# Keys and values projected ahead of the queries, two query projections among the first maxima, and the routed tiles normed and scattered in two halves

## The edit

In both projection stages keys and values of a batch are projected ahead of the queries, each with a semaphore of its own for its weights; the queries of the third and fourth batch are projected between the score tiles of the first maxima. ScalarE makes the middle parts that VectorE made. x of layer 0 is normed in two halves; for layer 1 the tiles that are not routed are normed within the last expert tiles, into other buffers, and the first context and two weights are loaded while the experts run. The routing arithmetic moves from the first projection stage to the last two groups of the first attention. The routed tiles are normed in two halves, with an inverse square root by Newton steps on VectorE, and scattered from another buffer. Combining takes two operations per tile where it took three.

```diff
+        k32 = KSt[:, :].bitcast(F32)
+        CT_NEXT = k32[:, 2048:3072].rearrange("p (c t) -> p c t", c=KC)
+        AW_NEXT = k32[:, 3072:4096].rearrange("p (c n) -> p c n", c=2 * KC)
...
+        XN_REST = [OT[:, :, :].rearrange("p q t -> p (q t)").rearrange("p (i n) -> p i n", i=TB),
+                   VS[:, :, :, :, :].rearrange("p g t h d -> p (g t h d)")[:, 0:TB * D].rearrange("p (i n) -> p i n", i=TB)]
+        XN_MOE = k32[:, 0:ROUTED * D].rearrange("p (i n) -> p i n", i=ROUTED)
...
+        def context(layer, p):
+            b = ORDER[layer][p]
+            return CT_NEXT if layer and p == 0 else CT[:, :, b * S:(b + 1) * S]
...
+        def normed(layer, p):
+            return XN_REST[p] if layer and p < 2 else XN[:, TB * ORDER[layer][p]:TB * ORDER[layer][p] + TB, :]
...
+            load_x(0)
+            load_x(1)
+            load_weight(sp, 0, 0, awq_in)
+            load_x(2)
+            load_x(3)
...
+            load_biases(sp, 1)
+            sp.dma_start(TGBO[:, :], io["attn_bvo"][1, 1].partition_broadcast(P)).then_inc(ab_in, 16)
+            load_weight(sp, 1, 1, awk_in)
+            load_context(sp, 1, 0)
+            load_weight(sp, 1, 2, awv_in)
...
-                    load_layer(sp, 1)
+                    load_context(sp, 1, 1)
+                    load_weight(sp, 1, 0, awq_in)
+                    load_context(sp, 1, 2)
+                    load_context(sp, 1, 3)
...
+            def low_part(layer, kind, p):
+                for c in range(KC):
+                    j = slot(kind, c)
+                    gp.wait_ge(mid_done, made(layer, kind, p, c) + 1)
+                    gp.tensor_tensor(part_of(j, 2), RB[:, c, :], part_of(j, 1), ALU.subtract).then_inc(lo_done, 1)
             def prep(layer):
-                for n in range(B * layer, B * layer + B):
-                    for j in range(4):
-                        gp.wait_ge(mid_done, 4 * n + j + 1)
-                        gp.tensor_tensor(part_of(j, 2), RB[:, j % 2, :], part_of(j, 1),
-                                         ALU.subtract).then_inc(lo_done, 1)
-                        if layer and n < B + 2:
-                            gather(TB * (n - B) + j)
...
-            gp.wait_ge(routed, 1)
+            gp.wait_ge(placed, 1)
             gp.wait_ge(zeroed, 16)
             for i in range(ROUTED):
-                gp.wait_ge(xn_ready, NORM_BASE["moe"] + i + 1)
+                gp.wait_ge(xn_ready, NORM_BASE["moe0"] + i + 1)
                 for k in range(TOPK):
                     gp.indirect_dma_start(out=xs_dram[:, :],
                                           out_offset=bass.IndirectOffsetOnAxis(ap=pos_i[:, k, i:i + 1], axis=0),
-                                          in_=XN[:, i, :], in_offset=None).then_inc(scattered, 16)
+                                          in_=XN_MOE[:, i, :], in_offset=None).then_inc(scattered, 16)
...
+            def high_parts(layer, kind, p):
+                for c in range(KC):
+                    act.wait_ge(qk_done, made(layer, kind, p, c) + 1)
+                    wait(act, part_out[slot(kind, c)], 32 * (B * layer + p))
+                    act.activation(part_of(slot(kind, c), 0), qk_bank(kind, p, c), ACT.Identity,
+                                   bias=bias_of(kind, c)).then_inc(hi_done, 1)
+                for c in range(KC):
+                    act.wait_ge(r_done, made(layer, kind, p, c) + 1)
+                    act.activation(part_of(slot(kind, c), 1), RB[:, c, :], ACT.Copy).then_inc(mid_done, 1)
...
+            def copy_xnt(layer, p):
+                for c in range(KC):
+                    act.wait_ge(tr_done, KC * (B * layer + p) + c + 1)
+                    if p > 0:
+                        act.wait_ge(qk_done, made(layer, "q", p - 1, KC - 1) + 1)
+                    act.activation(XNT[:, c, :], bank(c), ACT.Copy).then_inc(xnt_evac, 1)
+            def prep(layer):
+                act.wait_ge(ab_in, AB_IN[layer])
+                high_parts(layer, "k", 0)
+                if layer == 0:
+                    norm("first0")
+                high_parts(layer, "k", 1)
+                copy_xnt(layer, 0)
+                high_parts(layer, "q", 0)
+                if layer == 0:
+                    norm("first1")
+                    act.wait_ge(gates_in, 16)
+                    act.activation(tg[:, :], gates[:, :], ACT.Tanh).then_inc(tg_ready, 1)
+                high_parts(layer, "k", 2)
+                copy_xnt(layer, 1)
+                high_parts(layer, "q", 1)
+                if layer:
+                    norm("back0")
+                high_parts(layer, "k", 3)
+                copy_xnt(layer, 2)
+                high_parts(layer, "q", 2)
+                if layer:
+                    norm("back1")
+                copy_xnt(layer, 3)
+                high_parts(layer, "q", 3)
+                act.activation(table[:, :], zrow[:, 0:1], ACT.Exp)
...
+            def root_norm(name):
+                cols = norm_cols(name)
+                tiles = NORM_TILES[name]
+                for i in tiles:
+                    last = dve.bn_aggr(mv[:, i, :], stats[:, i, :])
+                link(dve, last)
+                link(dve, dve.tensor_scalar(ve[:, cols], mv[:, tiles[0]:tiles[-1] + 1, 1], EPS, None, ALU.add))
+                link(dve, dve.tensor_scalar(guess[:, cols], ve[:, cols].bitcast(I32), 1, None, ALU.arith_shift_right))
+                link(dve, dve.tensor_scalar(guess[:, cols], guess[:, cols], -1.0, ROOT_BITS, ALU.mult, ALU.add))
+                root = guess[:, cols].bitcast(F32)
+                for _ in range(3):
+                    link(dve, dve.scalar_tensor_tensor(nw1[:, cols], root, -0.5, root, ALU.mult, ALU.mult))
+                    link(dve, dve.tensor_tensor(nw2[:, cols], nw1[:, cols], ve[:, cols], ALU.mult))
+                    link(dve, dve.scalar_tensor_tensor(rstd[:, cols], nw2[:, cols], 1.5, root, ALU.add, ALU.mult))
+                    root = rstd[:, cols]
+            def moe_writes(name):
+                for i in NORM_TILES[name]:
+                    dve.tensor_scalar(XN_MOE[:, i, :], X[:, i, :], mv[:, i, 0:1], rstd[:, i:i + 1],
+                                      ALU.subtract, ALU.mult).then_inc(xn_ready, 1)
...
+            def rest_of(layer, kind, p, c):
+                at = made(layer, kind, p, c)
+                dve.wait_ge(hi_done, at + 1)
+                wait(dve, lo_done, at - 1)
+                dve.scalar_tensor_tensor(RB[:, c, :], qk_bank(kind, p, c), bias_of(kind, c), part_of(slot(kind, c), 0),
+                                         ALU.add, ALU.subtract).then_inc(r_done, 1)
+            def rests(layer, kind, p):
+                rest_of(layer, kind, p, 0)
+                rest_of(layer, kind, p, 1)
...
+            def norm_writes(name, layer, p, tiles):
+                link(dve, norm_rstd(name))
+                for i in tiles:
+                    dve.tensor_scalar(normed(layer, p + (i - tiles[0]) // TB)[:, (i - tiles[0]) % TB, :], X[:, i, :],
+                                      mv[:, i, 0:1], rstd[:, i:i + 1], ALU.subtract, ALU.mult).then_inc(xn_ready, 1)
...
+            def prep_first():
+                rests(0, "k", 0)
+                norm_var("first0")
+                route_ranks()
+                take_values(0, 0)
+                norm_writes("first0", 0, 0, NORM_TILES["first0"])
+                rests(0, "k", 1)
+                take_values(0, 1)
+                link(dve, norm_stats(NORM_TILES["first1"], "first1"))
+                norm_var("first1")
+                rests(0, "q", 0)
+                rests(0, "k", 2)
+                take_values(0, 2)
+                norm_writes("first1", 0, 2, NORM_TILES["first1"])
+                rests(0, "q", 1)
+                rests(0, "k", 3)
+                take_values(0, 3)
+                dve.wait_ge(v_taken, 8)
+                dve.memset(PV, 0.0).then_inc(pv_zero, 1)
+                maxima(0, 0, range(6))
+                rest_of(0, "q", 2, 0)
+                maxima(0, 0, range(6, 10))
+                rest_of(0, "q", 2, 1)
+                maxima(0, 0, range(10, 16))
+                rest_of(0, "q", 3, 0)
+                maxima(0, 1, range(4))
+                rest_of(0, "q", 3, 1)
+                maxima(0, 1, range(4, 16))
+            def prep_second():
+                rests(1, "k", 0)
+                take_values(1, 0)
+                rests(1, "k", 1)
+                take_values(1, 1)
+                rests(1, "q", 0)
+                rests(1, "k", 2)
+                take_values(1, 2)
+                combine(0)
+                combine(1)
+                rests(1, "q", 1)
+                combine(2)
+                combine(3)
+                dve.wait_ge(combined, TB)
+                link(dve, norm_stats(NORM_TILES["back0"], "back0"))
+                norm_var("back0")
+                rests(1, "k", 3)
+                norm_writes("back0", 1, 2, NORM_TILES["back0"])
+                take_values(1, 3)
```

(174 more changed lines are left out.)

290 lines of the change are left out of this document (151 added, 139 removed).

## The computation

```python
def _L0_xattn_ref(query, key, value, W_q, W_k, W_v, W_o):
    Q, K, V = proj(query, W_q), proj(key, W_k), proj(value, W_v)
    scores = jnp.einsum('bhqd,bhkd->bhqk', Q, K) / jnp.sqrt(jnp.float32(D_K))
    out = jnp.einsum('bhqk,bhkd->bhqd', jax.nn.softmax(scores, axis=-1), V)
    return out.transpose(0, 2, 1, 3).reshape(B, S, D_MODEL) @ W_o.T

def _L0_ffn_ref(x, scores, expert_weights, expert_indices, w1, w2, bias):
    order = jnp.argsort(flat_idx)
    tok = order // top_k
    xs = xf[tok]
    h = jax.nn.gelu(jax.lax.ragged_dot(xs, w1, tokens_per_expert), approximate=False)
    ys = jax.lax.ragged_dot(h, w2, tokens_per_expert) * flat_w[order][:, None]
    return jnp.zeros_like(xf).at[tok].add(ys).reshape(sl, bs, hs) + bias

x = x + jnp.tanh(g_xattn[0]) * _L0_xattn_ref(_layernorm(x), ctx_1024, ctx_1024, ...)
x = x + jnp.tanh(g_ffn[0]) * _L0_ffn_ref(_layernorm(x), ...)      # tokens of the first two batches
x = x + jnp.tanh(g_xattn[1]) * _L1_xattn_ref(_layernorm(x), ctx_1024, ctx_1024, ...)
x = x + jnp.tanh(g_ffn[1]) * _L1_ffn_ref(_layernorm(x), ...)
```

## The kernel as it stood

| | us |
|---|---|
| time before, median of 3 (lowest to highest) | 996.72 (995.42 to 997.26) |
| profiled execution, its own time | 995.76 |
| its span | 994.1 |
| PE, DVE, ACT, POOL busy | 878.8 (88%), 653.5 (66%), 479.7 (48%), 168.6 (17%) |

### Profiler output for the unedited kernel

How to read it: one execution, slowest core, us unless ns; L and a number is a source line. 1 busy time by engine, 2 the same in 40 slices (tenths; PEclk the granted TensorE clock), 3 DMA queues, 4 the chain that set the end, 5 groups by cost and what they waited for, 6 DMA issues and landing times.

```text
span 994.1 us, 13572 instructions
## 1 busy us (share of the span) xinstructions
PE 878.8 (88%) x4064; PEld 433.4 (44%) x4065; DVE 653.5 (66%) x1260; ACT 479.7 (48%) x625; POOL 168.6 (17%) x269
## 2 busy tenths in 40 slices
PE   4989999999983999999987779999999969995088
PEld 2542333333351666666654413333333554442077
DVE  5988888888450222222259887888888368688942
ACT  1232777777751111112122216777777666497750
POOL 3330111111118000000028212200001704000000
PEclk9895999999996999999999758999999999998589
DMA  7494746665435010111057891343430000000001
GB/s 230 133 282 81 203 118 161 166 170 145 129 106 175 22 32 32 37 33 35 27 166 229 193 225 39 80 88 82 83 80 8 1 1 0 1 0 0 0 33 53
DMA packets 71259, 91.44 MB, mean 92 GB/s; under 512 B 25894, under 2 KB 56870, under 8 KB 71206
## 3 DMA queue, kind: packets, MB, share of 16 engines
q1 hardware_dynamic: 62844, 67.38, 27.2%
q0 software_dynamic: 5584, 19.93, 6.2%
q10 hardware_dynamic: 2784, 3.54, 1.1%
HBM read 62.99 MB, written 27.44 MB: 91 GB/s over the span
## 4 chain that ended last, share of the span: by engine, by line
PE 77%; DVE 12%; issue 3%; DMA 3%; ACT 2%; POOL 1%; SPq 0%; DVEq 0%; POOLq 0%; ACTq 0%
PE PS L1433 12%; PE PS L1465 12%; PE PS L1454 11%; PE PS L1637 8%; PE PS L1615 8%; PE PS L1704 7%; PE PS L1722 4%; PE PS L1408 3%; PE PS L1571 3%; DVE MX L1078 2%; PE PS L1626 2%; DMA X<-in_x 2%; PE PS L1479 1%; DVE cmx L1344 1%; DMA BIG<-MR 1%
## 5 line engine op out<-in xcount | busy, mean ns | idle before, releaser
L1078 DVE TENSOR_REDUCE MX<-PS 128x1 f32<-128x512 f32 x512 | 320.1, 683 | 43.8 <-PE PS L1433 42.2
L780 ACT ACTIVATE Pt<-PS 128x1024 f32<-128x1024 f32 x256 | 248.6, 1021 | 113.7 <-PE PS L1454 113.7
L1433 PE MATMUL PS<-KSt,BIG 96*128 96x512 bf16 x512 | 189.3, 416 | 9.2 <-DVE PS L1101 5.3
L1454 PE MATMUL PS<-BIG,KSt 99*128 99x512 bf16 x512 | 153.5, 386 | 1.1 <-DMA BIG<-MR 1.1
L1465 PE MATMUL PS<-Pt,VS 128*17 128x512 f32 x1024 | 136.4, 598 | 0.0
L1433 PEld LDWEIGHTS PS<-KSt,BIG 96*128 96x128 bf16 x512 | 41.0, 99 | 163.9 <-DVE MX L1078 108.0
L1170 DVE COPY Pt<-PS 128x512 f32<-128x512 f32 x46 | 29.7, 686 | 87.0 <-PE PS L1626 87.0
L1637 PE MATMUL PS<-BIG,Pt 128*128 x368 | 84.2, 382 | 1.1 <-DVE Pt L1170 1.0
L1615 PE MATMUL PS<-BIG,KSt 128*128 x184 | 84.1, 600 | 0.6 <-DVE KSt L1175 0.4
L1704 PE MATMUL PS<-KSt,BIG 128*128 128x512 f32 x192 | 83.2, 593 | 1.6 <-DVE KSt L1267 0.9
L1454 PEld LDWEIGHTS PS<-BIG,KSt 99*128 99x128 bf16 x512 | 50.4, 99 | 56.2 <-issue 3.6
(11 more groups left out here) (169 smaller groups left out, 1000.8 us busy)
## 6 DMA issues: line engine op xcount, KB each, us to landing
qk_parts<-BIG SPq DMA_DIRECT2D x64, 192.0 KB
BIG<-in_w POOLq DMA_DIRECT2D x12, 1024.0 KB, 5.9
BIG<-qk_parts SPq DMA_DIRECT2D x32, 192.0 KB, 3.3
KSt<-qk_parts SPq DMA_DIRECT2D x32, 192.0 KB, 3.8
v_rows<-BIG SPq DMA_DIRECT2D x8, 544.0 KB
VS<-v_rows SPq DMA_DIRECT2D x32, 136.0 KB, 2.9
BIG<-qk_parts SPq DMA_DIRECT2D x32, 128.0 KB, 3.9
KSt<-qk_parts SPq DMA_DIRECT2D x32, 128.0 KB, 4.0
```

Of the source, the lines that this page charges most:

```text
L780: act.activation(PP[:, 2 * (kc % 2) + half, :, :].rearrange("p h t -> p (h t)"), ST[half], ACT.Exp, scale=DK ** -0.5).then_inc(exp_done, 1)
L1078: dve.tensor_reduce(MX[:, g % 2, i % TB, i // TB:i // TB + 1], ring(i), AX.X, ALU.max, negate=True).then_inc(max_taken, 1)
L1433: pe.matmul(ring(i), QS[0:ROWS, g, h, qc * P:(qc + 1) * P], KS[0:ROWS, g, h, :], start=True, stop=True).then_inc(max_done, 1)
L1454: last = pe.matmul(ST[half][:, i * S:(i + 1) * S], KS[0:ROWS + PARTS, g, h, kc * P:(kc + 1) * P], QS[0:ROWS + PARTS, g, h, :], start=True, ...
```

## Forecast, written ahead of the run

TensorE was taken as busy nearly all the time in attention loops and expert tiles, so only the seams gain: 9 + 10 + 11 - 2 = 28 us, to 969 us, range 960 to 980, with 0.94 for faster.

## Measured

New time over old: 0.9739, so faster.

| | us |
|---|---|
| before, median of 4 (lowest to highest) | 996.07 (995.36 to 997.26) |
| after, median of 4 | 970.27 (968.67 to 971.64) |
| ratio, 95% interval | 0.9739 (0.972 to 0.9759) |
| span of the profiled execution, before and after | 994.1, 969.7 |

What follows compares the result with a forecast made beforehand.

Steps and rivals of the forecast that it cites:

- Layer 0: forecast 9 us: Layer 0's projection stage and first maxima: 9 us gained in all.
- the first term: Layer 0, ahead of the first maximum: it should come at about 56 us instead of 70.
- 5 us given back among the maxima: Layer 0's first maxima: part given back to four VectorE remainders of 0.74 us and 8 us more TensorE work.
- the middle parts' move from VectorE to ScalarE: Layer 0's projection stage: VectorE loses these copies, one reason for the first maximum at 56 us instead of 70.
- the way to lose: Both first maxima: stores and reloads, not engines, set them, so they stay and loops move back; about 1004 us, slower 0.03.
- Between attention and experts: forecast 11 less 2: TensorE's 13.4 us wait for gathered rows: about 11 us go, against perhaps 2 us for added small operations.
- clause about late weights: Between attention and experts: about 11 us go unless the last expert weights land later.
- The 2 us that it charged for routing and two chains of small operations: Last updates of layer 0: routing and two short chains now lie among them, costing perhaps 2 us.
- Layer 1: forecast 10 us: Layer 1's projection stage and first maxima: 10 us gained, with the first maximum near 550 us instead of 576.6.
- the waits for normed tiles would go: Projection stages: 15.1 us of transposes waiting for normed tiles; layer 1's second-half norm moves into the last expert tiles.
- the price of VectorE's added work, about 12 us: Layer 1's first maxima: four remainders, four combines of 1.67 us and a norm added on VectorE, about 12 us.

## Looking back

### Why the sum came out right while its terms did not

**The main cause.** The 26 us (996.07 to 970.27 us, ratio 0.9739, interval 0.972 to 0.9759) come from the order of the work at three seams: the two projection stages and the passage from attention to the experts. The largest single piece is that the last two query projections of a layer lie among the first maxima. With all queries projected ahead of the first score tile again, and all else as changed, the kernel took 985.8 us, 16 us more by the ratios. With only the first queries put back ahead of the second batch's keys and values it took 977.1 us, 7 us more. With only the routed tiles normed and scattered in one piece it took 976.6 us, 7 us more. These add up to 30 us, over the 26: they are prices of undoing, not shares. Some 4 of the 16 us are a wait for stores that the kernel before had only in pieces of 2.5 us at most. Not tested is what the change does early for layer 1 (context and weights loaded, and half the tiles normed, while the experts run); its worth is read from the traces alone.

**Layer 0: forecast 9 us, measured 13.5 (the loop starts at 76.1 us instead of 89.6).** The mechanism held: keys and values fill the time in which the norms run. The step that failed is the size of the first term. The prediction put the first maximum at 56 us, and it came at 50.3 instead of 70.4. The parts can be read from the two timelines: 7.9 us of projections and transposes moved behind it (3.43 + 3.43 + 1.04); 4.5 us of waiting for normed tiles gone; the first projection starts at 8.0 instead of 12.0 us, because it no longer stands behind two small matmuls of the routing that waited for VectorE until 11.2 us; a wait of 2.7 us for a bank of TensorE's output that VectorE clears and one of 0.7 us for the transposed x are gone; and 2.8 us because the matmuls behind the old wait ran slow (9.81 us for sixteen instructions that take 7.03 us at the full clock; the granted clock was 0.82 from 20 to 30 us and 0.84 from 30 to 40 us, and is 1.00 there now). Less 2.0 us of new small waits and a slower first projection that is 20.6 us, against 20.1 measured. The prediction named the first two only; it had 14 us for the whole, and 5 us given back among the maxima where 6.6 were. With the first queries put back ahead, the wait and the slow matmuls came back together, 4.1 and 1.7 us, and the loop started 5.9 us later.

**VectorE's relief carried nothing that the runs resolve.** The prediction named the middle parts' move from VectorE to ScalarE as a reason for layer 0's gain. With the middle parts made by VectorE again the kernel took 970.2 us (ratio 0.9749 against 0.9739, 1 us with an uncertainty of about 2), although VectorE was then busy for 19.1 of 20 us from 30 to 50 us. It had been busy for 18.5 of these 20 us in the kernel before, which looked like a second limit. It was not: the first score tile came at 50.1 us with the copies and at 50.3 without them, TensorE being busy for 18.6 and 19.7 of these 20 us.

**Interleaving hides stores too.** The prediction took the crowded stores and reloads only as the way to lose. With all queries ahead of the first score tile, ScalarE stood for 7.9 us in layer 0 because the parts of the third batch's queries were not stored yet, with the DMA engines at a busy share above 1.0. With a second buffer for the parts that wait went and the kernel took 981.2 instead of 985.8 us. So some 4 of the 16 us are hidden stores. The wait itself is not gone in the changed kernel, where ScalarE still stands for 5.4 us ahead of 65.3 us, but VectorE has maxima to take and stands for only 2.5. The other 12 us belong to the order alone; the traces show 6.2 us of them in layer 0 and 4.6 in layer 1. That they are VectorE's 32 maxima, 20 us, starting earlier and covering the projections is read from the start of the maxima (50.7 instead of 63.6 us in layer 0). The fear that the stores hold both first maxima where they were did not come true: they came 20 us earlier in layer 0 and 23 in layer 1, counted from the end of the experts.

**Between attention and experts: forecast 11 less 2, measured 4.7 us.** The issue of the last scatter moved as forecast, from 222.0 to 212.8 us behind the start of layer 0's loop (311.57 - 89.57 and 288.82 - 76.07), 9.2 us; with the tiles in one piece it was 222.5. Then two things that the prediction did not price took half of it. The scatter landed 5.6 us after its issue instead of 2.4, which costs 3.2 us: the last 2 MB of expert weights now travel at the same time. With these loads put behind the first slot rows it landed in 3.5 us and TensorE waited 5.7 instead of 9.3 us; the timed runs (969.0 us) did not resolve that gain. And the first expert matmuls took 6.3 instead of 4.8 us, at a granted clock of 0.61 from 298 to 305 us. This second one differs from execution to execution: a kernel without the combining and norm of the second routed batch in layer 1, which is the same up to and through the experts, took 4.9 us for them.

The prediction's clause about late weights had the right pair of DMAs and the wrong victim: it was the scatter that came late. The 2 us that it charged for routing and two chains of small operations in the first attention were not there: the stretch from the loop's start to the end of TensorE's last output projection became 2 us shorter (213.1 to 211.1 us).

**Layer 1: forecast 10 us, measured 5.2.** The forecast put the first maximum 26.6 us earlier (550 instead of 576.6) and kept 10, so it gave 16.6 us back. Counted from the end of the experts, the first score tile came 23.3 us earlier, and from there to the loop it took 38.7 instead of 20.6 us, 18.1 given back. Both terms missed, by 3.3 and 1.5 us. In the first, the step that failed is that the waits for normed tiles would go: of 10.6 us in layer 1 before, 6.7 stay ahead of the first score tile. Beside the 3.9 us of them that did go, the 23.3 us are mostly the same 7.9 us of moved work as in layer 0, 2.8 us of waiting for the context, 2.7 us for the cleared bank, and some 4.8 us because matmuls behind the old waits ran slow (8.90 and 6.55 us for pieces that take 7.03 and 3.60 us at the full clock). In the second, the price of VectorE's added work, about 12 us, was about right (4.7 us of combining, 5.0 of statistics, root and writing, 3.0 of remainders), but not what its place costs: with two maxima and a remainder among it, the combining and norm take VectorE from 542.8 to 555.3 us, TensorE stands 12.6 us at the transposes, and then the rest of the maxima has to wait for TensorE in turn. Without the combining, statistics and root, some 8.5 us of work, the stretch took 30.2 us, 8.5 less, and the kernel 961.7 us (ratio 0.9673), which shows that this work is on the path with nearly its full length; the other 9.6 us of the growth stay without it. VectorE was idle for 19 of the 46 us ahead of the first maximum, but moving the work there was not tried; the gathers of its last tile are themselves issued only at 531 and 532 us, so they would have to move as well.

The three errors, +4.5 in layer 0, -4.3 between attention and experts and -4.8 us in layer 1, and 1 us behind the second loop's start left 24.4 us between the two profiled spans for a forecast of 28, and 26 us between the medians. That the total was right is partly luck: one error up covered half of two errors down.

### What to carry to other kernels

Read each seam by the start times of the same piece of work in both traces, and don't trust a right total: here three terms missed by about half and partly cancelled. When work moves off the bounding engine's path, look at what fills its wait and at what the clock does behind it; when work moves onto another engine, ask not only how long it is but whether the first engine stands while it runs. Before paying for the relief of an engine that is 9 tenths busy, see whether anyone waits for it.

### What the hardware showed

- A scatter's landing time depends on what else moves: 2.4 us with the weight loads through, 5.6 us beside 2 MB of them, 3.5 us with these behind it. Its issue did not change, 0.96 us every 1.27 us.
- A small operation of VectorE can take as long as GpSimd's beside it. In the kernel before, the first cast of layer 0 (128x16) took 4.55 us, from 5.44 to 9.99, while GpSimd's memset of three partitions ran from 3.04 to 9.96; in the kernel after, with that memset spread over all partitions (0.26 us instead of 6.92), the same cast took 0.17 us. Both lines of before and then the cast after:

```profile
3.04 6.92 POOL L605 MEMSET KSt<- 3x8192 bf16 x1
```

```profile
5.44 4.55 DVE L949 CAST idxf<-idx 128x16 f32<-128x16 int32 x1 [5.44 <-DMA idx<-in_expert_indices]
```

```profile
4.41 0.17 DVE L1083 CAST idxf<-idx 128x16 f32<-128x16 int32 x1 [4.41 <-DMA idx<-in_expert_indices]
```

The Trainium skill, page "SBUF — State Buffer", section "Who interferes with whom", says that VectorE and GpSimd share one pair of ports, that whoever issues first holds it for the whole instruction, and that a VectorE cast can contend for it, where its operands allow the mode that uses two ports. If this cast runs in that mode, it waits for the memset by that rule; the two ends, 9.99 and 9.96 us, agree, and no run here tells the mode.

- TensorE's clock was low in and behind its waits, and that had its price, but not one that follows the wait's length. The first eight expert matmul instructions behind the wait for slot rows took 4.83 us after 13.4 us of waiting in the kernel before, 6.28 us after 9.3 in the kernel after, and 4.90 us after 8.7 in the kernel without the combining and norm of layer 1's second routed batch; the next eight took 3.7 us in all three:

```profile
317.61 4.83 PE L1615 MATMUL PS<-BIG,KSt 128*128 x8 [0.38 <-DVE KSt L1175]
```

```profile
298.21 6.28 PE L1925 MATMUL PS<-BIG,KSt 128*128 x8 [0.42 <-issue]
```

```profile
297.28 4.90 PE L1921 MATMUL PS<-BIG,KSt 128*128 x8 [0.43 <-DVE KSt L1424]
```

In the kernel after, the granted clock was 0.66 from 286 to 298 us, 0.61 from 298 to 305 us, and 1.00 in layer 0's projection stage, where TensorE no longer waits for normed tiles (1.00 is the 2.4 GHz level, 0.50 the 1.2 GHz level, and values between are means over both). The Trainium skill, page "TensorE: Matmul & The Clock Gate", section "What's actually happening", says that the clock of the array is set by how busy the engine has been recently. These values agree with it. The profile's busy share alone does not tell the level, though: in layer 1's maxima stage before, from 576 to 597 us, the granted clock was 0.50 with TensorE shown busy for 18.2 of 21 us.
